# A fused Mamba and mixture-of-experts layer on eight cores: one z slice in the first stage, seven spread over the scan

**Profile.** One profiled execution on the slowest core, in us unless ns is written; L12 is line 12 of the kernel. 1 busy time (PEld: TensorE's weight loads), 2 busy tenths in 40 slices (PEclk: granted clock), 3 DMA queues, 4 the chain that ended last, 5 costly groups with the idle time before them and its releaser, 6 DMA issues. The chain is left out here.

```text
span 2614.6 us, 42894 instructions; the slowest of 8 cores (2545.4 to 2614.6 us)
## 1 busy us (share of the span) xinstructions
PE 2384.9 (91%) x13636; PEld 1130.0 (43%) x13636; DVE 1347.5 (52%) x2090; ACT 1083.6 (41%) x1440; POOL 432.1 (17%) x466
## 2 busy tenths in 40 slices
PE   4998899999999998958679999899989969999999
PEld 2664454454544444523234444444434424444444
DVE  4766633443333333348577767676657734433342
ACT  3873344344444433447466656565546520000000
POOL 0000122222232222202121212121111000000000
PEclk9999899999999999968799999999989979999999
DMA  9632626465456645355876377859573464644331
GB/s 207 211 126 49 128 81 137 111 148 117 113 118 135 126 103 116 81 108 151 181 166 141 95 154 144 171 107 175 110 152 87 111 203 193 225 145 170 136 129 49
DMA packets 187599, 353.48 MB, mean 135 GB/s; under 512 B 66328, under 2 KB 132120, under 8 KB 169336
## 3 DMA queue, kind: packets, MB, share of 16 engines
q0 software_dynamic: 67600, 156.38, 33.2%
q1 hardware_dynamic: 107574, 178.65, 20.5%
q10 hardware_dynamic: 12210, 15.70, 1.9%
HBM read 893.12 MB, written 109.08 MB: 383 GB/s over the span
## 5 line engine op out<-in xcount | busy, mean ns | idle before, releaser
L915 PE MATMUL psumAll<-xnTb,wx 128*128 128x512 bf16 x2176 | 491.3, 381 | 2.1 <-PEq L491 2.1
L1592 PE MATMUL psumAll<-wbuf,early 128*128 128x512 bf16 x1248 | 317.5, 400 | 44.5 <-DMA wbuf<-wdn,wi 36.0
L915 PEld LDWEIGHTS psumAll<-xnTb,wx 128*128 128x128 bf16 x2176 | 212.1, 98 | 251.4 <-issue 10.8
L897 PE MATMUL psumAll<-wbuf,upbuf 128*128 128x512 bf16 x1248 | 294.6, 390 | 11.8 <-DMA wbuf<-wup,wi 11.8
L1495 POOL DMA_INDIRECT wbuf<-wdn,wi x152 | 156.2, 1028 | 746.4 <-PE psumAll L1592 746.0
L1061 DVE SCALAR_TENSOR_TENSOR cacc<-psumAll,convw_s,cacc 128x1023 f32<-128x1023 f32 (+2 forms) x204 | 260.6, 1277 | 11.5 <-DVE cacc L1061 0.5
L756 POOL DMA_INDIRECT wbuf<-wup,wi x156 | 154.8, 992 | 440.6 <-PE psumAll L897 409.4
L1592 PEld LDWEIGHTS psumAll<-wbuf,early 128*128 128x128 bf16 x1248 | 124.5, 102 | 203.4 <-issue 78.4
L1964 DVE SCALAR_TENSOR_TENSOR acc<-psumAll,rst,acc 128x512 f32<-128x512 f32 x64 | 47.8, 749 | 280.7 <-PE psumAll L2004 280.3
L897 PEld LDWEIGHTS psumAll<-wbuf,upbuf 128*128 128x128 bf16 x1248 | 117.9, 100 | 168.0 <-issue 45.6
L1545 PE MATMUL psumAll<-wzs,xnTb 128*128 128x512 bf16 x768 | 178.2, 386 | 0.5 <-DVE early L1740 0.5
(11 more groups left out here) (238 smaller groups left out, 3336.5 us busy)
## 6 DMA issues: line engine op xcount, KB each, us to landing
ys<-yst SPq DMA_DIRECT2D x156, 128.0 KB
wx<-wx POOLq DMA_DIRECT2D x34, 512.0 KB
xt<-x SPq DMA_DIRECT2D x16, 1024.0 KB, 7.3
early<-xg SPq DMA_DIRECT2D x32, 512.0 KB
ygt<-ygs SPq DMA_DIRECT2D x128, 128.0 KB
acc<-x SPq DMA_DIRECT2D x16, 1024.0 KB, 5.7
out<-acc SPq DMA_DIRECT2D x16, 1024.0 KB, 4.7
xg<-xgst SPq DMA_DIRECT2D x63, 256.0 KB
```

Source lines behind the costliest of these rows:

```text
L897: m = e.matmul(bank[:, :], xT[b % 2][:, k * 128:(k + 1) * 128], wbuf[h][:, k * 512:(k + 1) * 512], start=False, stop=(k == KT - 1))
L915: m = e.matmul(pb[conv_bank(n, b2)][:, :], wx[j % 3][:, k * 128:(k + 1) * 128], self.xnT[:, k, t0:t0 + 512], start=(k == 0), stop=(k == KT ...
L1592: m = e.matmul(bank[:, :], hd[b % 2][:, j * 128:(j + 1) * 128], w[:, j * 512:(j + 1) * 512], start=(j == 0), stop=(j == 7))
```

**Timings so far.**

| | before |
|---|---|
| time, median of 3 runs | 2604.48 us (2582.17 to 2626.1) |
| the profiled execution: its own time | 2616.14 us |
| span of its slowest core (core 1); fastest core | 2614.6 us; 2545.4 us |
| TensorE (PE) busy in the span | 2384.9 us (91%) |
| VectorE (DVE), ScalarE (ACT), GpSimd (POOL) busy | 1347.5, 1083.6, 432.1 us |
| mean granted TensorE clock, cores 0 to 7 | 0.954 to 0.967 |

**Computes.**

```python
def reference(x, in_proj_w, conv_w, conv_b, dt_bias, A_log, D, norm_w, out_proj_w,
              Wg1, Wg2, Wup, bup, Wdown, bdown):          # x: (8, 2048, 2048) f32
    xn = layernorm(x)
    # Mamba branch: I = 4096, N = 128, 64 heads of 64
    z, xBC, dt = split(xn @ in_proj_w.T, [I, I + I + 2 * N])      # z: (b, l, 4096)
    x1, B, C = split(silu(causal_conv4(xBC) + conv_b), [I, I + N])
    dt = clip(softplus(dt + dt_bias), 0, 100)
    y = ssd_scan(x1 * dt, dt * -exp(A_log), B, C) + x1 * D        # chunked scan, per head
    y = norm_w * (y * rsqrt(mean(y * y) + eps)) * silu(z)
    attn = y @ out_proj_w.T
    # MoE branch: 8 experts of width 1024, 2 chosen per token
    scores = softmax of the top 2 of tanh(xn @ Wg1.T) @ Wg2.T
    ffn = sum_e scores[e] * (silu(xn @ Wup[e].T + bup[e]) @ Wdown[e].T + bdown[e])
    return x + attn + ffn
```

**Modification.** One z slice instead of two is computed in the first stage. The other seven, 112 groups of 16 matmuls, are spread evenly over items 6 to 121 of the scan; each group is gated into a tile of its own (`zo`), stored to a DRAM tensor `zg`, and every item now loads its z from DRAM two items ahead. The 156 down projections are spread evenly over items 2 to 119. The B-C products (`gram`) are made in 4 groups of 4 chunks instead of 16 of one. The wait for the last hidden-row stores moves from the end of the second stage to the first load of a later block. For the output projection the second tile of y is loaded within the scan, while the first gather of expert rows moves from the scan's end to the output stage.

```diff
@@ build, scan_inputs, load_z
-        self.zs_h = self.dint("zs", [T, 1024], BF16)
+        self.zs_h = self.dint("zs", [T, 512], BF16)
+        self.zg_h = self.dint("zg", [7 * NCH, 128, 512], BF16)
-        self.ya0, self.yb0 = [self.late[:, I4 + b * D:I4 + (b + 1) * D] for b in range(2)]
+        self.ygc1 = self.late[:, I4:2 * I4]
...
+        src = (self.zs_h[c * CH:(c + 1) * CH, fs * 512:(fs + 1) * 512] if fs < 1
+               else self.zg_h[k - NCH])
+        e.dma_start(self.z16[k % 3], src).then_inc(self.s_zl[k % 3], 16)
@@ phase1: load of the weights (pool) and the matmuls (tensor)
-            for j in range(2):
-                e.dma_start(wz[j], self.wz_h[j]).then_inc(s_wz[j], 16)
+            e.dma_start(wz[0], self.wz_h[0]).then_inc(s_wz[0], 16)
...
                 transposes(t, hi[t % 2], 0, s_hi, s_evh, s_thi)
                 if t >= 1:
-                    zgroup(t - 1, 0)
+                    zgroup(t - 1)
                 transposes(t, lo[t % 2], 2, s_lo, s_evl, s_tlo)
                 if t >= 1:
-                    zgroup(t - 1, 1)
@@ phase2: end of sync
-            e.wait_ge(s_hst, 16 * NBLK)
@@ phase3
+        zo = [self.sb(f"zo{b}", [128, 512], BF16, st) for b in range(2)]
...
-        NZ0 = 2 * NCH
-        D0, D1, DQ = 4, 121, 45
+        NZ0, NZ = NCH, 7 * NCH
+        D0, D1 = 2, 120
+        Z0, Z1 = 6, 122
 
         def downs(k):
-            if k < D0 or k >= D1:
+            if not D0 <= k < D1:
                 return range(0)
-            if k < NZ0:
-                w = NZ0 - D0
-                return range(DQ * (k - D0) // w, DQ * (k - D0 + 1) // w)
-            w = D1 - NZ0
-            return range(DQ + (NDU - DQ) * (k - NZ0) // w,
-                         DQ + (NDU - DQ) * (k - NZ0 + 1) // w)
+            w = D1 - D0
+            return range(NDU * (k - D0) // w, NDU * (k - D0 + 1) // w)
+
+        def zgroups(k):
+            if not Z0 <= k < Z1:
+                return range(0)
+            w = Z1 - Z0
+            return range(NZ * (k - Z0) // w, NZ * (k - Z0 + 1) // w)
@@ phase3: sync
-                if k + 2 < NZ0:
+                if k >= 1:
+                    for g in zgroups(k - 1):
+                        e.wait_ge(s_zs, g + 1)
+                        e.dma_start(self.zg_h[g], zo[g % 2][:, :]).then_inc(s_zo[g % 2], 16)
+                if k + 2 < NI:
                     if k >= 1:
                         e.wait_ge(s_yg, k)
+                    if k + 2 >= NZ0:
+                        g = k + 2 - NZ0
+                        e.wait_ge(s_zo[g % 2], 16 * (g // 2 + 1))
                     self.load_z(e, k + 2)
...
                         e.wait_ge(s_dn, n)
+                        e.wait_ge(self.s_hst, 16 * NBLK)
                         self.load_h(e, n // 4 + 1)
...
                     e.dma_start(self.ygc0, self.ygt_h[0]).then_inc(self.s_ygc[0], 16)
+                    e.dma_start(self.ygc1, self.ygt_h[1]).then_inc(self.s_ygc[1], 16)
@@ phase3: pool
-                if k == LATE_ROWS:
-                    e.wait_ge(s_zm, 5 * NCH)
-                    for b in range(4):
-                        e.wait_ge(s_ys[b], 16 * (NDU // 4))
-                    self.gather_rows(e, slot, 0, self.ya0, self.yb0)
@@ phase3: tensor
                 ydiag(k)
-                if NZ0 <= k + 1 < NI:
-                    zgroup(k + 1)
+                for g in zgroups(k):
+                    zgroup(g)
                 for n in d2:
                     down(n)
@@ phase3: scalar
-                if k >= NZ0:
-                    tanh_z(k)
+                if k >= 1:
+                    for g in zgroups(k - 1):
+                        tanh_z(g)
                 if k + 1 < NI:
                     dexp(k + 1)
@@ phase3: vector
-                if k >= NZ0:
-                    gate_z(k)
                 if k >= 2:
                     evict_ygt(k - 2)
                 if 1 <= c < NCH - 1:
                     decay_state(k)
                 if c >= 1:
                     scale_off(k)
-                if k + 1 < NCH:
+                if k >= 1:
+                    for g in zgroups(k - 1):
+                        gate_z(g)
+                if k + 1 < 4:
                     gram_mask(k + 1)
@@ phase4: sync, pool
-            e.dma_start(ygc[1], self.ygt_h[1]).then_inc(s_yg[1], 16)
...
-            for t in range(1, NTT):
+            for t in range(NTT):
                 rows(t)
```

More of the change, by code:

```diff
@@ L197, in scan_inputs @@
         self.s_hd = [self.sem(f"hd_loaded{b}") for b in range(2)]
+        self.s_hst = self.sem("h_stored")
         self.s_xst = [self.sem(f"x_stored{b}") for b in range(2)]
@@ L229, in load_z @@
         fs, c = divmod(k, NCH)
-        e.dma_start(self.z16[k % 3],
-                    self.zs_h[c * CH:(c + 1) * CH, fs * 512:(fs + 1) * 512]
-                    ).then_inc(self.s_zl[k % 3], 16)
+        src = (self.zs_h[c * CH:(c + 1) * CH, fs * 512:(fs + 1) * 512] if fs < 1
+               else self.zg_h[k - NCH])
+        e.dma_start(self.z16[k % 3], src).then_inc(self.s_zl[k % 3], 16)
     def gather_rows(self, e, last, t, ya, yb):
@@ L294, in store_z @@
             def store_z(t):
-                for j in range(2):
[L296 to L299, removed]
+                e.wait_ge(s_z, t + 1)
+                e.dma_start(self.zs_h[t * 128:(t + 1) * 128, :], z16[t % 4][:, :]
+                            ).then_inc(s_zst[t % 4], 16)
             for t in range(NTT):
@@ L315, in sync @@
             for b in range(4):
-                e.wait_ge(s_zst[b], 16 * 8)
+                e.wait_ge(s_zst[b], 16 * 4)
         def pool(e):
@@ L411, in silu @@
             def silu(t):
[L412 to L418, removed]
+                e.wait_ge(s_zm, t + 1)
+                if t >= 4:
+                    e.wait_ge(s_zst[t % 4], 16 * (t // 4))
+                e.activation(z16[t % 4][:, :], pb[4 + t % 3][:, :], AF.Silu).then_inc(s_z, 1)
             e.wait_ge(s_prep, 1)
@@ L449, in transposes, with zgroup @@
                     m.then_inc(s_out, 1)
-            def zgroup(t, j):
-                n = 2 * t + j
-                e.wait_ge(s_wz[j], 16)
+            def zgroup(t):
+                e.wait_ge(s_wz[0], 16)
                 e.wait_ge(s_evh, 2 * t + 2)
-                if n >= 3:
-                    e.wait_ge(s_z, n - 2)
+                if t >= 3:
+                    e.wait_ge(s_z, t - 2)
                 for k in range(KT):
-                    m = e.matmul(pb[4 + n % 3][:, :], self.xnT[:, k, t * 128:(t + 1) * 128],
-                                 wz[j][:, k * 512:(k + 1) * 512],
+                    m = e.matmul(pb[4 + t % 3][:, :], self.xnT[:, k, t * 128:(t + 1) * 128],
+                                 wz[0][:, k * 512:(k + 1) * 512],
                                  start=(k == 0), stop=(k == KT - 1))
@@ L486, in tensor @@
                     small(t - 1)
-            zgroup(NTT - 1, 0)
-            zgroup(NTT - 1, 1)
+            zgroup(NTT - 1)
             small(NTT - 1)
@@ L575, in phase2 @@
         s_he = self.sem("h_evicted")
-        s_hst = self.sem("h_stored")
+        s_hst = self.s_hst
         cd = Count("cv2", "cv1", "cv0")
@@ L1342, in phase3 @@
         s_zs = self.sem("z_gated")
+        s_zo = [self.sem(f"z_group_stored{b}") for b in range(2)]
         s_yo = self.sem("yoff_matmul")
@@ L1365, in phase3 @@
         NDU = 4 * NBLK
-        NZ0 = 2 * NCH
-        D0, D1, DQ = 4, 121, 45
+        NZ0, NZ = NCH, 7 * NCH
+        D0, D1 = 2, 120
+        Z0, Z1 = 6, 122
         def downs(k):
-            if k < D0 or k >= D1:
+            if not D0 <= k < D1:
                 return range(0)
-            if k < NZ0:
-                w = NZ0 - D0
-                return range(DQ * (k - D0) // w, DQ * (k - D0 + 1) // w)
-            w = D1 - NZ0
-            return range(DQ + (NDU - DQ) * (k - NZ0) // w,
-                         DQ + (NDU - DQ) * (k - NZ0 + 1) // w)
+            w = D1 - D0
[5 more added lines that the diff above has]
+            return range(NZ * (k - Z0) // w, NZ * (k - Z0 + 1) // w)
+        zitem = {g: k for k in range(NI) for g in zgroups(k)}
         def first_downs(k):
@@ L1405, in x_item @@
             return xc[(k // 4) % 2].rearrange("p (j t c) -> p j t c", j=4, t=4)[:, :, k % 4, :]
-        LATE, LATE_ROWS = 7 * NCH + 5, 7 * NCH + 12
+        LATE = 7 * NCH + 5
         ring = []
@@ L1468, in sync @@
                 if k == LATE:
-                    e.wait_ge(s_zm, 5 * NCH)
+                    e.wait_ge(s_zm, 6 * NCH)
                     for b in range(3):
-                        e.wait_ge(s_ygst[b], 16 * len(range(b, 7 * NCH + 1, 3)))
+                        e.wait_ge(s_ygst[b], 16 * len(range(b, 7 * NCH + 2, 3)))
                     e.dma_start(self.ygc0, self.ygt_h[0]).then_inc(self.s_ygc[0], 16)
+                    e.dma_start(self.ygc1, self.ygt_h[1]).then_inc(self.s_ygc[1], 16)
             store_y(NI - 2)
@@ L1482, in pool @@
             e.reg_mov(row, EXP * 128 - 1)
```

(71 more changed lines are left out.)

**Predicted.** TensorE was taken to set the end nearly everywhere. From 2604 us, 38 (first stage), 30 (scan) and 12 (output stage) came off, giving 2524, stated as 2530 for extra DMA work; range 2485 to 2590 us.

**Outcome.** Run time went up by 2.8%.

| | before | after |
|---|---|---|
| time, median | 2615.29 us (2582.17 to 2755.21, 4 runs) | 2668.32 us (2647.45 to 2674.74, 4 runs) |
| ratio after / before | | 1.0275, 95% interval 1.0149 to 1.0402 |
| profiled execution: own time, span of its slowest core | 2616.14, 2614.6 us (core 1) | 2674.74, 2673.2 us (core 5) |
| TensorE busy in that span | 2384.9 us (91%) | 2386.0 us (89%) |
| DMA packets of that core, MB | 187599, 353.48 | 215252, 378.70 |

What follows compares the result with a forecast made beforehand.

Steps and rivals of the forecast that it cites:

- First stage: First stage: one z group less per tile saves 2 us on each of 16 tiles, plus some 6 us at the start; 38 us.
- Scan, filling the early items: Scan: 58 us of moved z matmuls fill idle time and hold the clock up; 995 us becomes about 965, 30 less.
- Scan, the price of the traffic: Extra DMA work takes something back from the gains: the sum of 2524 us is stated as 2530.
- The forecast's own clause for the slower side: Stores and loads crowd DMA engines, weights come later, 58 us unhidden beside 50 us of new waits: 2662 us; slower 0.08.
- The gates no longer wait on a fresh z group: Scan: gates stop waiting for newly computed z; given as part of the scan's 30 us gain, without a size of its own.
- Output stage: Output stage: early load of the second y tile removes most of a 14.4 us wait, later gather has time; 12 us less.

**Why the prediction was wrong.**

The forecast was 2530 us (2485 to 2590) and faster; the kernel took 2668 us in the median, 1.0275 times (1.0149 to 1.0402) the kernel before.

**The main cause of the outcome.** The change sends every gated z group of the scan to DRAM and back, 112 stores and 112 loads of 128 KB. With this trip left out, and the waits that belong to it, the kernel took 2604.8 us, ratio 1.0023 (0.998 to 1.0067) to the kernel before, so the trip is the whole of the net loss. With 112 stores and 112 loads of the same size at the same places, but no compute engine waiting on a z tile, the ratio was 1.0218 (1.0164 to 1.0272): about three quarters of the loss needs no such wait and comes by what the trip does to the other transfers. Whether it does so by its time on the DMA engines or by its place in SyncE's program, with the waits there, is open.

In the longest wait, 31 us in which weights took 80% of the DMA engines, SyncE's hardware queue moved 1.65 MB, a piece of 128 KB per 2.5 us; in a like burst of the kernel before, 0.77 MB in 25 us, one per 4.3 us. Counted in such pieces, an item of 7.3 us needs 1.25 expert-row stores, 1 y store, 0.6 of hidden rows and 1 of x before, 3.9 in all, and 5.9 after. As an estimate, an item's transfers take 15 to 25 us in a burst instead of 10 to 17, both longer than the item, so the queue falls behind faster, by 8 to 18 us per item instead of 3 to 10, and the buffers of two to four tiles are used up sooner. In the wait of 28.5 us TensorE's clock fell to 0.50, and 16 matmuls behind it took 6.0 instead of 3.6 us.

**First stage: right, a little too large.** It said that VectorE and ScalarE, 80% busy, would bound a tile once a z group left it, and took 38 us off. The second stage began at 169.7 us instead of 201.0, mean of the cores: 31 us. TensorE's waits on VectorE's cast of the next tile rose from 22.8 to 42.6 us on core 5, as that bound implies.

**Scan, filling the early items: right in kind, too large in size.** It added 58 us of moved matmuls and expected idle time and low clock to give back 88 us, a net of -30. The 88 us were too much by its own rows: taking busy time by its clock off each stretch, 185 - 139.5 x 0.82 = 71 us of the scan's first 185 us were idle time or low clock, and 810 - 741.6 x 0.95 = 105 us of the rest, so it was wrong too that most of the loss lay in that first part. The first 32 items did take in 25 groups at little cost (31 us more on core 5). But with the trip left out, the scan was still 25 us longer than before (965.2 against 940.1 us): idle time fell by 20 us, from 84 to 64, and the clock rose only from 0.948 to 0.956. The forecast treated idle time as room that work can fill; part of it is the wait for transfers. With the bulk weight loads left out as well (five slices of the z weight and 24 pieces of the output weights), idle time fell to 38 us and the scan to 930 us: 10 us less than before, where a gain of 30 was forecast with these loads in place.

**Scan, the price of the traffic: the step that failed.** The forecast gave the extra DMA work 6 us, from 2524 to 2530, with no working for them, and held the DMA engines to be 0.65 busy. The mean hid the bursts: in the 31 us of the longest wait the DMA engines were busy throughout, 80% of it on weights, and a burst of 25 us with 89% of it on weights was there in the kernel before. The trip's measured price is 60 us of the scan (1025.5 us with it, 965.2 without), ten times the 6 us. The forecast's own clause for the slower side, 58 us of work not hidden and 50 us of new waits, gave 2662 us and was nearly the measured 2668, but partly by luck: the measured terms of the scan are 25 and 60 us instead of 58 and 50. It also named the wrong victim: not the weights came later (TensorE's wait on down weights, 15 us in the mean of the cores before, is gone on all of them) but the small tiles beside them.

**"The gates no longer wait on a fresh z group": no gain.** Before, the gate computed in place, and TensorE waited for it for 0.5 us in the whole scan. Now VectorE waits 77 us on the store and the load of z tiles on the slowest core, and TensorE 73 us for the gate.

**Output stage: right in kind, half in size.** 12 us expected, 5.7 us measured (480.5 to 474.8 us). The 14.4 us wait on the second y tile is gone; TensorE waits 1.9 us on the third tile (core 5; 2.6 us before) and 4.5 us on VectorE, which waits 31.1 us for its first residual tile (39.4 us before).

**Deeper buffers would not have saved it.** With 4 instead of 2 store tiles, 5 instead of 3 load tiles and loads one item earlier the kernel took 2667.5 us, ratio 1.0266 (1.0207 to 1.0324). The waits left the z tiles and appeared on the stores of y (133 us) and of the expert rows (83 us). Here the buffers moved the wait to other users of the same queue and did not shorten it. In this kernel one tanh tile instead of two made the room, whose own price was not measured.

**What to carry to other kernels.**

Before work is spread into a stage's idle time, ask whether that idle time is itself a wait for transfers, and whether what carries the result there adds load to the queue that the stage already waits on. Read the DMA share in windows as short as one long wait, not over the stage: 0.69 on average was 1.00 over the 31 us of the longest wait. Before a result takes a trip through DRAM, count the transfers per step on that queue at the rate which it has in a burst, and test the trip with nothing waiting on its tiles: here that kept three quarters of the loss, and more buffers did not help.

**What the runs showed of the hardware.**

The issue of a 128 KB transfer on SyncE took 0.32 us in quiet stretches and up to 16.9 us (a z store at 1471.6 us) where software-queue weights filled the DMA engines, 90% of their time from 1471 to 1488 us; the next issue in SyncE's program began only behind it. In the longest wait a packet of the hardware queue, 1 KB most often, took 0.05 us of a DMA engine and one of the weight queue 0.55 us in the mean; in that stretch the hardware queue got 19% of the engines' time and the software queue 80%. After TensorE had sat idle for 28.5 us, its granted clock was 0.50 for the first 3 us of matmuls and 1.00 from 6 us on.
